# A two-layer convolution block on one Trainium2 core: how the denominators of the direct heads are computed

**Profile.** How to read it: one execution, slowest core, us unless ns; L and a number is a source line. 1 busy time by engine, 2 the same in 40 slices (tenths; PEclk the granted TensorE clock), 3 DMA queues, 4 the chain that set the end, 5 groups by cost and what they waited for, 6 DMA issues and landing times. The chain is left out here.

```text
span 3243.1 us, 72706 instructions
## 1 busy us (share of the span) xinstructions
PE 3033.4 (94%) x28192; PEld 2067.9 (64%) x28192; DVE 1947.0 (60%) x3459; ACT 1396.7 (43%) x2097; POOL 1241.3 (38%) x848
## 2 busy tenths in 40 slices
PE   3999999999999996999999999999967999999999
PEld 1566565655666665888888888888853555555454
DVE  7665665656666553454455445445457788777773
ACT  2636455454636344554555554555412222222220
POOL 4133131404123124544544554554454443544430
PEclk9999999999999998999999999999968999999999
DMA  6585756666584558666676676676333333433331
GB/s 200 173 253 142 212 173 189 186 176 196 143 255 123 178 165 193 165 160 146 160 166 145 153 169 147 162 166 145 91 119 111 128 120 112 145 130 130 114 115 72
DMA packets 310029, 504.95 MB, mean 156 GB/s; under 512 B 20528, under 2 KB 203952, under 8 KB 297392
## 3 DMA queue, kind: packets, MB, share of 16 engines
q1 hardware_dynamic: 309680, 500.09, 55.3%
HBM read 277.06 MB, written 222.95 MB: 154 GB/s over the span
## 5 line engine op out<-in xcount | busy, mean ns | idle before, releaser
L1696 PE MATMUL bank<-o_XQ,o_w 128*128 128x512 f16 x2304 | 517.6, 383 | 4.3 <-POOL o_XQ L1346 4.0
L994 POOL TENSOR_TENSOR c_Xv<-c_Pv,c_Xv 128x1088 f16<-128x1088 f32 x128 | 275.5, 2186 | 542.2 <-ACT c_Xv L1012 542.2
L1696 PEld LDWEIGHTS bank<-o_XQ,o_w 128*128 128x128 f16 x2304 | 225.1, 98 | 274.1 <-issue 10.0
L116 PE MATMUL bank<-c_W5k,c_Xk 128*128 128x128 f16 x2048 | 354.0, 220 | 23.0 <-DVE c_Xk L1049 18.0
L116 PE MATMUL bank<-c_W5v,c_Xv 128*128 128x128 f16 x2048 | 352.1, 220 | 4.0 <-issue 4.0
L117 PE MATMUL bank<-c_W5k,c_Xk 128*128 128x128 f16 x2048 | 354.0, 220 | 0.0
L118 PE MATMUL bank<-c_W5k,c_Xk 128*128 128x128 f16 x2048 | 354.0, 220 | 0.0
L117 PE MATMUL bank<-c_W5v,c_Xv 128*128 128x128 f16 x2048 | 352.1, 220 | 0.0
L118 PE MATMUL bank<-c_W5v,c_Xv 128*128 128x128 f16 x2048 | 352.1, 220 | 0.0
L116 PE MATMUL bank<-d_XH,d_wqh 128*128 128x512 f16 x768 | 294.5, 384 | 29.8 <-DVE d_XL L523 12.5
L117 PE MATMUL bank<-d_XH,d_wql 128*128 128x512 f16 x768 | 294.1, 383 | 0.0
(11 more groups left out here) (179 smaller groups left out, 8136.4 us busy)
## 6 DMA issues: line engine op xcount, KB each, us to landing
grids<-d_G SPq DMA_DIRECT2D x48, 2312.0 KB, 12.0
c_Pk<-grids SPq DMA_DIRECT2D x32, 1156.0 KB, 8.5
c_Pv<-grids SPq DMA_DIRECT2D x32, 1156.0 KB, 13.6
c_Pq<-grids SPq DMA_DIRECT2D x32, 1156.0 KB, 17.6
d_X<-xp SPq DMA_DIRECT2D x32, 1024.0 KB, 13.5
d_XR<-xp SPq DMA_DIRECT2D x64, 512.0 KB, 4.3
x1a<-d_XR SPq DMA_DIRECT2D x64, 512.0 KB, 5.8
qconv<-c_Q SPq DMA_DIRECT2D x256, 128.0 KB, 6.5
```

The source lines that it names most:

```text
L116: nc.tensor.matmul(out, wh, mh, start=start, stop=False)
L994: pool.tensor_tensor(rows_of_blocks(kind, odd, i, 1), grid_rows(kind, odd, i), rows_of_blocks(kind, odd, i, 0), ALU.subtract).then_inc(spl ...
L1696: ins = nc.tensor.matmul(ps(("c", i))[:], w1[:, tap * 2 + kt, mt * 128:(mt + 1) * 128], view(XQ[par], kt * PADW * PADW + (8 * n + tap // 3 ...
```

**Starting point.**

| what | value |
|---|---|
| median time | 3249.6 us |
| the profiled execution's own time, its span | 3244.9 us, 3243.1 us |
| busy over the span: TensorE, VectorE, ScalarE, GpSimd | 94%, 60%, 43%, 38% |
| 160 to 230 us: TensorE, VectorE, ScalarE, GpSimd busy | 69.91, 48.96, 25.41, 30.46 us of 70 |
| 160 to 230 us: granted clock, DMA share | 1.00, 0.73 |
| mean granted clock of TensorE | 0.976 |
| DMA, median to landing: store `x1a<-d_XR`, load `d_XR<-xp` | 5.8 us, 4.3 us |
| VectorE in a pair of steps: dsum 0.29, rden 0.95, two qf 1.31, two statistics 0.69 each, one grid copy 0.69, two add_x 1.29 | 5.91 us in sum |

**Task.**

```python
def _L0_conv_ref(x, w_qkv, w_dw, w_pw, w_proj):
    qkv = _conv2d(x, w_qkv)
    agg = _conv2d(_conv2d(qkv, w_dw, groups=3 * td, pad=2), w_pw, groups=3 * HEADS)
    ms = jnp.concatenate([qkv, agg], axis=1)
    ...
    q, k, v = jnp.split(ms, 3, axis=-1)
    q, k = relu(q), relu(k)
    v = jnp.pad(v, (..., (0, 1)), constant_values=1.0)
    kv = jnp.einsum('bgnd,bgne->bgde', k, v)
    out = jnp.einsum('bgnd,bgde->bgne', q, kv)
    out = out[..., :-1] / (out[..., -1:] + EPS)      # out[..., -1:] is the denominator
    return _conv2d(out, w_proj)

x = x + _L0_conv_ref(_gn(x), ...)
x = x + _L1_conv_ref(_gn(x), ...)    # 3x3 convolution with quantised operands
```

**Change tried.** ScalarE copies each chunk of `RF` to f16 (`RH`, two buffers), GpSimd subtracts to make the low half (`RL`, one buffer), and the denominators are computed from `RH`, `RL` and two f16 halves of the averaged keys (`DM`) with `matmul_pairs`, where they were f32 products of `RF` and `DF`. ScalarE makes `RH` of chunks 0 and 1 at step 0, and from then on that of chunk s + 1 at step 2s, behind `repeat_reciprocals`. GpSimd makes `RL` of chunk n once the denominators of chunk n - 1 are through. VectorE makes `DM` in two operations more per half image. An unused identity in f16 (`id16`) goes.

```diff
@@ -142,6 +142,9 @@
         RF = sb("RF", [128, 2, NPIX], f32)
         TV = [sb(f"TV{i}", [128, 2 * 4 * 130], f16) for i in range(2)]
         XR = [sb(f"XR{i}", [128, 2, CHUNK], f32) for i in range(2)]
+        RH = [sb(f"RH{i}", [128, 2, CHUNK], f16) for i in range(2)]
+        RL = sb("RL", [128, 2, CHUNK], f16)
+        DM = sb("DM", [128, 2, 2, 16], f16)
         zero = sb("zero", [128, 1], f32)
         A = normalised_attention_tiles(sb, 1)
         N = group_norm_tiles(sb)
@@ -160,12 +163,12 @@
         pw_at, pws_at = dw_at + 6 * 25, dw_at + 6 * 25 + 6 * D
         assert pws_at + 6 * D <= 2 * NPIX
         GN_BANK = 3
-        LINKS = 16
+        LINKS = 20
 
         wp = sb("wp", [128, 2, 256], f32)
         w_in, w_high, w_low = signal("w_in", 2, 16), signal("w_high", 1), signal("w_low", 2)
         zeroed = signal("zeroed", 6)
-        const_in, const_done = signal("const_in", 4, 16), signal("const_done", 2)
+        const_in, const_done = signal("const_in", 4, 16), signal("const_done", 1)
         taps_in, pad_zeroed, pad_chain = signal("taps_in", 2, 16), signal("pad_zeroed", 2), signal("pad_chain", 1)
         padded, pad_stored = signal("padded", 1), [signal(f"pad_stored{i}", BLK, 16) for i in range(2)]
         x_in = [signal(f"x_in{i}", 1, 16) for i in range(NCH // 2)]
@@ -184,7 +187,8 @@
         chain = signal("chain", LINKS)
         bd_ready, bd_full, bdt_done = signal("bd_ready", 2), signal("bd_full", 2), signal("bdt_done", 2)
         we_full, we_high, we_low = signal("we_full", 2), signal("we_high", 2), signal("we_low", 2)
-        df_ready = signal("df_ready", 2)
+        dm_ready = signal("dm_ready", 2)
+        rs_high, rs_low = signal("rs_high", 16), signal("rs_low", 16)
         den_full, den_read, rd_done, rx_done = (signal(n, NCH) for n in ("den_full", "den_read", "rd_done", "rx_done"))
         rb_full, qf_done = signal("rb_full", 16), signal("qf_done", 16)
         qh_done, ql_done, o_full, o_done = (signal(n, 16) for n in ("qh_done", "ql_done", "o_full", "o_done"))
@@ -324,8 +328,20 @@
                     for at in ebuf_at:
                         pool.memset(view(RF16, at, (1, BLK * 2 * EROW)), 0.0).then_inc(pad_zeroed.sem, 1)
 
+                def direct_q_low(b, n):
+
+                    pool.wait_ge(den_full.sem, den_full.at(b, n - 1))
+                    for t in range(2):
+                        pool.wait_ge(rs_high.sem, rs_high.at(b, 2 * n + t))
+                        pool.tensor_tensor(RL[:, t, :], RF[:, t, cols(n)], RH[n % 2][:, t, :],
+                                           ALU.subtract).then_inc(rs_low.sem, 1)
+
                 def attend(b, i):
                     n = i // 2 - 1
+                    if i == 0:
+                        direct_q_low(b, 0)
+                    if i % 2 == 0 and i // 2 + 1 < NCH:
+                        direct_q_low(b, i // 2 + 1)
                     if i % 2 and 0 <= n < NCH:
 
                         for t in range(2):
@@ -411,6 +427,13 @@
                     act.activation(view(A["rdx"][n % 2], 0, (D, 128), (1, D)), view(A["rden"][n % 2], 0, (1, 128), (0, D)),
                                    ACT.Copy).then_inc(rx_done.sem, 1)
 
+                def direct_q_high(b, n):
+
+                    act.wait_ge(den_full.sem, den_full.at(b, n - 2))
+                    act.wait_ge(q_relu.sem, q_relu.at(b, NCH + n))
+                    for t in range(2):
+                        act.activation(RH[n % 2][:, t, :], RF[:, t, cols(n)], ACT.Copy).then_inc(rs_high.sem, 1)
+
                 def scaled_q_high(b, n):
                     act.wait_ge(o_full.sem, o_full.at(b, 2 * (n - 2) + 1))
                     for t in range(2):
@@ -427,8 +450,13 @@
 
                 def attend(b, i):
                     s = i // 2
+                    if i == 0:
+                        direct_q_high(b, 0)
+                        direct_q_high(b, 1)
                     if i % 2 == 0 and s < NCH:
                         repeat_reciprocals(b, s)
+                    if i % 2 == 0 and 2 <= s + 1 < NCH:
+                        direct_q_high(b, s + 1)
                     elif i % 2 and 1 <= s <= NCH:
                         scaled_q_high(b, s - 1)
@@ -558,8 +586,10 @@
                     link(nc.vector.reciprocal(KS[:, t, 3:4], KS[:, t, 2:3]))
                     nc.vector.scalar_tensor_tensor(A["BD"][:], kv[:, 0:128], KS[:, t, 3:4], K.mask8[:],
                                                    ALU.mult, ALU.mult).then_inc(bd_ready.sem, 1)
-                    nc.vector.tensor_scalar(DF[:, t, :], K.headsel[:], KS[:, t, 1:2], None, ALU.mult)\
-                        .then_inc(df_ready.sem, 1)
+                    link(nc.vector.tensor_scalar(DF[:, t, :], K.headsel[:], KS[:, t, 1:2], None, ALU.mult))
+                    link(nc.vector.tensor_copy(DM[:, t, 0, :], DF[:, t, :]))
+                    nc.vector.tensor_tensor(DM[:, t, 1, :], DF[:, t, :], DM[:, t, 0, :], ALU.subtract)\
+                        .then_inc(dm_ready.sem, 1)
 
                 def projection_low(b, t):
                     dve.wait_ge(we_high.sem, we_high.at(b, t))
@@ -626,7 +656,6 @@
 
                 def first(dve):
                     dve.wait_ge(const_in.sem, const_in.at(0, 3))
-                    nc.vector.tensor_copy(K.id16[:], K.id32[:]).then_inc(const_done.sem, 1)
                     nc.vector.tensor_scalar(K.gavg[:], K.mask8[:], 1.0 / D, None, ALU.mult).then_inc(const_done.sem, 1)
                     dve.wait_ge(w_in.sem, w_in.at(0, 1))
                     nc.vector.tensor_scalar(wqh[:], ws, SW, None, ALU.mult).then_inc(w_high.sem, 1)
@@ -777,19 +806,16 @@
 
                 def denominators(b, n):
                     if n == 0:
-                        pe.wait_ge(df_ready.sem, df_ready.at(b, 1))
-                        pe.wait_ge(q_relu.sem, q_relu.at(b, 15))
-
-                    if n == 0:
+                        pe.wait_ge(dm_ready.sem, dm_ready.at(b, 1))
                         pe.wait_ge(tk_low.sem, tk_low.at(b, 2 * NG - 2))
                     else:
                         pe.wait_ge(den_read.sem, den_read.at(b, n - 1))
+                    pe.wait_ge(rs_low.sem, rs_low.at(b, 2 * n + 1))
                     for p4 in range(4):
                         for t in range(2):
                             c = (p4 * 2 + t) * 16
-                            ins = nc.tensor.matmul(ps(("den", n))[:, c:c + 16],
-                                                   view(RF, t * NPIX + n * CHUNK + p4 * 128, (1, 128)), DF[:, t, :],
-                                                   start=True, stop=True)
+                            q = [v[:, t, p4 * 128:(p4 + 1) * 128] for v in (RH[n % 2], RL)]
+                            ins = matmul_pairs(nc, ps(("den", n))[:, c:c + 16], q, (DM[:, t, 0, :], DM[:, t, 1, :]), True, True)
                     ins.then_inc(den_full.sem, 1)
 
                 def spread(b, n):
@@ -825,7 +851,7 @@
                         ins.then_inc(o_full.sem, 1)
 
                 def first(pe):
-                    pe.wait_ge(const_done.sem, const_done.at(0, 1))
+                    pe.wait_ge(const_done.sem, const_done.at(0, 0))
                     pe.wait_ge(w_low.sem, w_low.at(0, 1))
                     group_mean(0, alone=True)
                     group_var(0)
@@ -1733,7 +1759,6 @@
 
 
         K.id32 = sb("id32", [128, 128], f32)
-        K.id16 = sb("id16", [128, 128], f16)
         K.mask8 = sb("mask8", [128, 128], f32)
         K.gavg = sb("gavg", [128, 128], f32)
         K.headsel = sb("headsel", [128, 16], f32)
```

**After the run.** The edit cost 2.0% of the run time.

The changed kernel takes 3311.03 us (3304.54 to 3315.75) where the kernel before takes 3246.63 us: a ratio of 1.0198, with a 95% interval from 1.0173 to 1.0224. It is 64 us slower, and the range of the prediction ended at 3254 us.

A forecast was written before the change was run, and what follows sets the result against it. The prediction took TensorE to bound the kernel where the change acts. It summed 77 - 17 - 28 - 10 = 22 us gained from 3249.6 us and predicted 3226 us, range 3200 to 3254 us.

The forecast's parts named there:

- The saving: TensorE's denominators as f16 matmuls take 0.61 us instead of 1.81 us: 1.2 us saved a chunk, 77 us in all.
- the fresh wait at chunk 0: At each image's first chunk TensorE stands until ScalarE and GpSimd make the halves: about 3.5 us, 8 x 3.5 = 28 us lost.
- The ring: Chain from one chunk's denominators through sum, reciprocals and new halves to the next denominators: 6.2 us, just inside the 6.6 us pair.
- the last image, which was to gain nothing: No projections run beside its attention, so latencies set its pairs: no gain there, 8 x 1.2 = 10 us less.
- The term for late work: Waiting in the pairs of steps for late VectorE and transfers: 0.3 us per pair, 56 x 0.3 = 17 us.
- the way to the other side: Late VectorE, store or load makes the ring outlast the pair, which stays near 7.8 us: 3278 us; chance of slower 0.15.

**Why the prediction was wrong.**

**The main cause.** The kernel became 64 us slower because GpSimd works through its program in order. The low half of q for chunk 0, which TensorE now needs at the first step of each image's attention, stands there behind eight splits of the next image's input into f16 halves. TensorE waited 10.6 to 12.3 us for it in each of seven images, 78 us in sum, and 106.2 us for all low halves together. With a wait for the last of these splits added to the kernel before, f32 products kept and none of the new work, that kernel lost 58 us (3255.98 to 3314.01 us). With three of the eight splits moved behind the first low halves in the changed kernel, 43 of the 64 us came back.

**What was right.** The denominators take 0.61 us of TensorE, as forecast, and an undisturbed pair of steps, one chunk's share of the attention, fell from 7.79 to 6.70 us (6.6 us forecast). The saving was a little too large: 1.2 us a chunk came from 1.81 us between starts of weight loads, and between starts of matmuls the f32 denominators took 1.70 us, so that 1.09 us was saved, 64 x 1.09 = 70 us and not 77 us.

**The step that failed.** The prediction saw the fresh wait at chunk 0 and priced it at about 3.5 us: a copy of a projected chunk, one high half, two subtractions. That sum takes GpSimd to be free at that moment. It was not: in the trace before it splits input from 293.7 to 314.8 us, while the denominators begin at 306.07 us. The splits for the later chunks could run late until then, since the first result of GpSimd that the attention itself needs comes at its sixth step. For chunk 0 of all eight images 28 us were forecast and 82 us were waited. The last image shows the price without the queue: no splits stand ahead of its low half, and there TensorE waited 3.5 us, as forecast. With three splits moved behind the low halves, the waits of the seven others were 3.8 to 5.6 us.

**The ring did not fit everywhere.** The new halves lengthen the ring from one chunk's denominators to the next to 6.2 us by the prediction, and that was compared with a pair of 6.6 us. The length was right. But a pair has that length only where an output projection runs beside it. From chunk 1 to chunk 2 there is none: the denominators came 5.20 us apart there before, and come 6.2 to 6.3 us apart now, of which TensorE waits 2.0 us, in each of seven images, 14 us in sum. In the last image, which was to gain nothing, the pairs went from 5.20 to 6.23 us, so it lost.

**The term for late work was too small as well.** Late VectorE and late transfers were given 0.3 us a pair, 17 us in all. With the low half left out, so that GpSimd has no part in the denominators, the kernel took 3250.35 us against 3251.68 us: nothing was gained. TensorE's waits behind the buffer of the residual rose from 10.4 to 52.3 us, and it waited 19.7 us for the high halves. The load into that buffer waits for a store which lands 13.4 us after its issue, behind a 2.3 MB store of a grid, where the prediction reckoned with the median of 5.8 us. The kernel before had the same late load, and its longer pairs hid most of it. The prediction named this only as the way to the other side, and took a pair that stays near 7.8 us as the sign of it; it acts once or twice an image. Without the loads of the residual the kernel, with GpSimd's and ScalarE's orders mended, took 3230.46 us, 21 us faster than before.

**The new work was not free.** With all halves made and none used, the kernel took 3281.21 us against 3255.98 us: TensorE waited 36.7 us for the low half of the scaled q, which now stands behind the new subtractions in GpSimd's queue (1.0 us before). In the changed kernel this wait was 3.2 us, so it adds little to the 64 us; with three of the splits moved behind the low halves it was 7.9 us.

**The sum.** TensorE was idle for 209.7 us of the span before and for 320.3 us after, 111 us more, of which the low halves are 106 us. It was busy for 3033.4 us before and for 2986.2 us after, 47 us less. The shorter denominators alone would have made that 70 us, so the other work took 23 us longer, and that is the clock: in the phase of the direct heads it was at half for 31 us before and for 130 us after, and TensorE worked during 25 and 69 us of them, which makes (69 - 25) / 2 = 22 us. The prediction had no term for the clock. Waits and clock together give 111 - 47 = 64 us, the 63.4 us by which the span grew but for rounding. The busy times rest on modelled ends of matmuls. The forecast itself was 2 us below its own sum: 3249.6 - 22 is 3228 us, and it said 3226 us.

**What to carry to other kernels.**

A new consumer of an engine's result is to be priced from where that engine stands in its own program at that moment, not from its busy share: GpSimd was busy for 38% of the span and still held TensorE up for 10.6 us. Before a shorter stage is counted as a gain, look for waits that come once per outer iteration, such as a load behind a store into the same buffer behind a large store; they absorb in one place what was saved in many. With the halves of chunk 0 made early and the splits in part behind them the kernel was still 11 us slower than before (3266.66 against 3255.98 us); it was faster only with the loads of the residual left out as well.

**What the runs showed of the hardware.**

- The granted clock fell to half speed during TensorE's waits of 8 to 12 us, and stayed there for a few us of work behind them: it was 0.68 in the wait from 316 to 326.4 us and 0.51 in the 3.6 us after it. Behind the 8.08 us wait for the residual, with the low half left out, it was 0.61 over 8 us. In the kernel before it was 1.00 from 306.3 to 326 us. Shorter waits were followed by it too: it was 0.57 from 653 to 657 us in the kernel before, behind a wait of 3.2 us. At half speed the 16 f32 products of a chunk's denominators took 3.43 us, and 1.70 us at full speed.
- An f16 product with 16 columns starts every 25 ns: 24 in 0.61 us. The Trainium skill states this floor in "TensorE: Matmul & The Clock Gate", section "Wait — 56ns, not 53.3ns?": start to start never falls below about 25 ns, however few the columns. The trace agrees.
- GpSimd's subtraction takes 1.15 to 1.17 us with VectorE idle or at other work, and mostly 1.49 us beside VectorE's own subtraction of SBUF tiles (28 of the 35 that overlap one in the kernel before), so its backlog is longer than its usual duration says. The Trainium skill, in "GPSIMD Engine Reference", section "1. Specifications", says that its SBUF interfaces are shared with VectorE, with contention where VectorE has two SBUF inputs. The trace agrees by these two durations.
- A 512 KB store issued 0.8 us behind a 2.3 MB store landed 13.4 us after its issue, with the low half left out, and 12.7 us after it in the kernel before, where the median of such stores is 5.8 us.
